# Attention by transposed scores, with the maxima as contraction rows, and projections in chunks of 512 tokens

## What was changed

The projections run in 4 chunks of 512 tokens: all of w_k, w_v and w_q is loaded whole at the start, x comes in four buffers, and the turning of the next chunk's tokens stands between this chunk's k and v matmuls. ScalarE makes the projections' copies. GpSimd issues the weight conversion right behind the three weights and five memsets.

Attention takes 4 units of 512 queries by 16 heads. Scores are made twice. Once as queries by keys, in four banks of 512 columns, for VectorE's maxima alone, two heads ahead. Once transposed, as keys by queries: the negated maxima (as two bf16 rows, a value and its remainder) are turned by TensorE and copied by ScalarE into rows 64 and 65 of the head's q operand, beside rows of ones in its k operand, so that the contraction over 66 rows gives the score minus the maximum. ScalarE's exponential of that is the stationary operand of the product with v directly; v has a 65th column of ones that gives the row sum. VectorE divides and writes the result, and adds x, loaded a second time, later. Each head's operands kA (64x2048) and qA (64x512) are brought by DMA from kF and qF, two heads in advance.

```diff
+        def tensor_scores_turned(t, hd, tq):
+            n = st_unit(hd, tq)
+            if tq == 0:
+                t.wait_ge(kq_in[hd % 2], 32 * (hd // 2 + 1))
+                t.wait_ge(st_read, nm_unit(hd) + 1)
+            if n >= NST:
+                t.wait_ge(st_read, n - NST + 1)
+            t.matmul(st_ps[n % NST][:, :], kA[hd % 2][0:66, tq * 128:(tq + 1) * 128],
+                     qA[hd % 2][0:66, :], start=True, stop=True).then_inc(st_mm, 1)
...
+        def tensor_values(t, hd, tq):
...
+            for j in range(4):
+                ins = t.matmul(av4[:, j, :], PT[n % NP][:, j * 128:(j + 1) * 128], vA[:, tq, h, :],
+                               start=(tq == 0 and j == 0), stop=(tq == 15 and j == 3))
...
         def tensor_attention(t):
+            for hd in range(NHD + 1):
+                for s in range(16):
+                    tensor_scores(t, hd + 2, s)
+                    if hd < NHD:
+                        if s == NM_SLOT and hd + 1 < NHD:
+                            tensor_turn_maxima(t, hd + 1)
+                        tensor_scores_turned(t, hd, s)
+                    for back, tq in AV_SLOTS[s]:
+                        if 0 <= hd - back < NHD:
+                            tensor_values(t, hd - back, tq)
...
+        def vector_max(v, hd, f):
+            n = hd * 16 + f
+            v.wait_ge(s_mm, n + 1)
+            col = (hd % 3) * 16 + f
+            v.reduce_max(nmx[:, col:col + 1], smx[n % 4][:, :], AX.X, negate=True).then_inc(s_max, 1)
...
+        def scalar_exp(s, hd, tq):
+            n, p = st_unit(hd, tq), hd * 16 + tq
+            s.wait_ge(st_mm, n + 1)
+            if p >= NP:
+                s.wait_ge(av_mm, p - NP + 1)
+            s.activation(PT[p % NP][:, :], st_ps[n % NST][:, :], AF.Exp).then_inc(st_read, 1)
...
+        def gpsimd_projection_weights(g):
...
+            for wn in "kvq":
+                for hf in range(2):
+                    g.dma_start(out=w_sb[wn][:, hf * 4096:(hf + 1) * 4096].rearrange(
+                                    "p (kc f) -> p kc f", kc=4),
+                                in_=w_of[wn][hf * 512:(hf + 1) * 512, :].rearrange(
+                                    "(kc p) f -> p kc f", p=128)).then_inc(w_in[wn], 16)
...
         def gpsimd_constants(g):
-            g.wait_ge(at_add, NU * 8)
-            g.wait_ge(pts_s, NU * 32)
+            g.wait_ge(x_added, TC)
             g.dma_start(out=rw_sb[:, :].rearrange("p (kc e) -> p kc e", kc=8),
                         in_=rw_d.rearrange("(kc p) e -> p kc e", p=128)).then_inc(rw_in, 16)
...
+            for hd in range(2, NHD):
+                s.wait_ge(st_mm, st_unit(hd - 2, 15) + 1)
+                sync_head_operands(s, hd)
...
+        def sync_head_operands(s, hd):
+            u, h = hd // 16, hd % 16
+            c, hb = h // 2, (h % 2) * 64
+            s.dma_start(out=kA[hd % 2][0:64, :],
+                        in_=kF[hb:hb + 64, c * 2048:(c + 1) * 2048]).then_inc(kq_in[hd % 2], 16)
+            s.dma_start(out=qA[hd % 2][0:64, :],
+                        in_=qF[hb:hb + 64, c * 2048 + u * 512: c * 2048 + (u + 1) * 512]
+                        ).then_inc(kq_in[hd % 2], 16)
```

More of the change, by code:

```diff
@@ L18 @@
 DC = D // 128
-NU = 8
+NU = 4
+NHD = NU * H
 N_CORES = 8
@@ L26 @@
 NU_ALL = NB * 8 * G
[L27 to L32, removed]
+NP = 10
+NST = 3
+AV_SLOTS = [[(1, 12), (1, 13)], [(1, 14)], [(1, 15)], [], [], [],
+            [(0, 0), (0, 1)], [(0, 2)], [(0, 3), (0, 4)], [(0, 5)], [(0, 6)], [(0, 7)],
+            [(0, 8)], [(0, 9)], [(0, 10)], [(0, 11)]]
+NM_SLOT = 9
 def build_nc():
@@ L62, in sem @@
             return E(nc.semaphore(name))
-        x_in = sem("x_in")
-        slab_in = [sem(f"slab_in{i}") for i in range(2)]
+        x_in = [sem(f"x_in{i}") for i in range(4)]
+        w_in = {wn: sem(f"w{wn}_in") for wn in "kvq"}
+        kq_in = [sem(f"kq_in{i}") for i in range(2)]
+        xa_in = [sem(f"xa_in{i}") for i in range(4)]
         const_in = sem("const_in")
@@ L91, in build_nc @@
         proj_evict = sem("proj_evict")
+        ones_done = sem("ones_done")
         s_mm = sem("s_mm")
         s_max = sem("s_max")
[L95 to L99, removed]
+        nm_ready = sem("nm_ready")
+        st_mm = sem("st_mm")
+        st_read = sem("st_read")
         av_mm = sem("av_mm")
-        at_copy = sem("at_copy")
-        at_tp = sem("at_tp")
-        at_add = sem("at_add")
+        av_norm = sem("av_norm")
+        x_added = sem("x_added")
         zero_done = sem("zero_done")
@@ L149, in build_nc @@
         lnt = at("lnt", 0.4375, [128, 12], F32)
-        nmax = at("nmax", 0.5, [128, 20], F32)
-        dens = at("dens", 0.59375, [128, 20], F32)
-        recips = at("recips", 0.6875, [128, 8], F32)
+        st1 = at("st1", 0.5, [128, 8], F32)
+        nmx = at("nmx", 0.5625, [128, 48], F32)
+        nm4 = at("nm4", 0.75, [128, 4], F32)
+        rcp = at("rcp", 0.78125, [128, 4], F32)
+        w_sb = {wn: at(f"w{wn}", 1 + 16 * i, [128, DC * 1024], BF16) for i, wn in enumerate("kvq")}
+        xq = [at(f"xq{i}", 49 + 4 * i, [128, 1024], F32) for i in range(4)]
+        xlnC = [at(f"xlnC{i}", 186 + 8 * i, [128, DC * 512], BF16) for i in range(2)]
+        xtmp = at("xtmp", 202, [128, 2 * 1024], BF16)
+        io_a = at("io_a", 206, [128, 128], F32)
+        io_b = at("io_b", 206.5, [128, 128], F32)
         xr = at("xr", 1, [128, TC * 1024], F32)
         kF = at("kF", 65, [128, DC * 2048], BF16)
[L156 to L166, removed]
+        qF = at("qF", 97, [128, DC * 2048], BF16)
+        vA = at("vA", 129, [128, TC, H, 65], BF16)
+        kA = [at(f"kA{i}", 162 + 4 * i, [128, 2048], BF16) for i in range(2)]
+        qA = [at(f"qA{i}", 170 + i, [128, 512], BF16) for i in range(2)]
+        PT = [at(f"PT{i}", 172 + i, [128, 512], BF16) for i in range(NP)]
+        nmz = [at(f"nmz{i}", 182 + i, [128, 4, 66], BF16) for i in range(2)]
+        xa = [at(f"xa{i}", 186 + 4 * i, [128, 1024], F32) for i in range(4)]
+        zero = at("zero", 184, [128, 512], BF16)
         xnF = at("xnF", 65, [128, DC * 2048], BF16)
@@ L214, in build_nc @@
             P = ph.enter_context
-            S5 = [P(nc.psum_tensor(f"S5_{i}", [128, 512], F32)) for i in range(5)]
-            PT2 = [P(nc.psum_tensor(f"PT2_{i}", [128, 1024], BF16)) for i in range(2)]
-            av_ps = P(nc.psum_tensor("avps", [128, 256], F32))
+            smx = [P(nc.psum_tensor(f"smx{i}", [128, 512], F32)) for i in range(4)]
+            st_ps = [P(nc.psum_tensor(f"stps{i}", [128, 512], F32)) for i in range(NST)]
+            av_ps = P(nc.psum_tensor("avps", [128, 512], F32))
         with ExitStack() as ph:
@@ L228, in over_experts, with st_unit, nm_unit, tensor_turn_tokens @@
             return a.unsqueeze(2).to_broadcast([128, TC, 8])
[L232 to L242, removed]
+        av4 = av_ps[:, 0:260].rearrange("p (j d) -> p j d", d=65)
+        def st_unit(hd, t):
+            return 1 + hd * 17 + t + (t >= NM_SLOT and hd + 1 < NHD)
+        def nm_unit(hd):
+            return 0 if hd == 0 else 1 + (hd - 1) * 17 + NM_SLOT
+        def tensor_turn_tokens(t, cc):
+            for i in range(4):
+                tc = cc * 4 + i
                 t.wait_ge(ln1_norm, tc + 1)
@@ L252, in tensor_norm_and_projections @@
[L252 to L275, removed]
@@ L290, in tensor_transpose_probs @@
[L290 to L310, removed]
@@ L312, in tensor_values @@
[L312 to L327, removed]
-            ins.then_inc(av_mm, 1)
[L329 to L334, removed]
@@ L336, in tensor_attention, with tensor_norm_and_projections @@
-        def tensor_attention(t):
[L337 to L351, removed]
-                        if pend:
-                            tensor_transpose_probs(t, u, i, 3)
-                    elif pend:
-                        for fp in range(4):
-                            tensor_transpose_probs(t, u, i, fp)
-                    if i >= 3 and i % 2 == 1:
-                        tensor_values(t, u, i)
+        def tensor_norm_and_projections(t):
+            t.wait_ge(ident_done, 1)
+            tensor_turn_tokens(t, 0)
+            for cc in range(4):
+                xc = xlnC[cc % 2]
+                t.wait_ge(ln1_evict, cc * 4 + 4)
+                for wi, wn in enumerate("kvq"):
+                    if cc == 0:
+                        t.wait_ge(w_in[wn], 32)
+                    for r in range(8):
+                        g = (cc * 3 + wi) * 8 + r
+                        if g >= 4:
+                            t.wait_ge(proj_evict, g - 3)
+                        for kc in range(DC):
+                            if wn == "v":
+                                tt, dh = r // 2, r % 2
+                                ins = t.matmul(
+                                    pj_ps[g % 4][:, :],
+                                    xc[:, kc * 512 + tt * 128: kc * 512 + (tt + 1) * 128],
+                                    w_sb["v"][:, kc * 1024 + dh * 512: kc * 1024 + (dh + 1) * 512],
```

(195 more changed lines are left out.)

181 lines of the change are left out of this document (31 added, 150 removed).

## The computation

```python
x = x + attn(layernorm(x))          # q, k, v = ln @ w_Q, ln @ w_K, ln @ w_V
#   scores = q k^T / 8 ; probs = softmax(scores) ; attn = probs v
xn = layernorm(x) * gamma + beta
logits = xn @ router_w ; topv, topi = top_k(softmax(logits), 2)
out = sum_e comb[:, e] * swiglu(xn, gate_up_w[e], down_w[e])
out = out + swiglu(xn, shared_gate_up_w, shared_down_w)
return x + out
```

## The kernel as it stood

| | |
|---|---|
| time, median of 3 runs | 4873.78 us (4871.77 to 5014.61) |
| the profiled execution's own time | 4877.21 us |
| its span on the slowest core | 4875.7 us (cores: 4832.5 to 4875.7) |
| busy, share of the span | PE 74%, DVE 40%, ACT 31%, POOL 10% |
| x landed (16 tiles, 8.4 MB), in the chain | 12.27 us to 36.73 us (24.46 us) |
| first exponential of attention shown in the chain | 317.09 us |
| mean DMA share, 0 to 122 us / 122 to 244 us | 0.59 / 0.24 |
| layer norm and normalisation after attention, in the chain | 2409.80 us to 2492.02 us |
| chain of waits, share of the span | PE 59%, DVE 13%, ACT 11%, issue 8%, DVE's queue 6% |

### Its profile

How to read it: one execution, slowest core, us unless ns; L and a number is a source line. 1 busy time by engine, 2 the same in 40 slices (tenths; PEclk the granted TensorE clock), 3 DMA queues, 4 the chain that set the end, 5 groups by cost and what they waited for, 6 DMA issues and landing times.

```text
span 4875.7 us, 58865 instructions; the slowest of 8 cores (4832.5 to 4875.7 us)
## 1 busy us (share of the span) xinstructions
PE 3622.4 (74%) x19808; PEld 1866.7 (38%) x19808; DVE 1935.4 (40%) x4752; ACT 1491.1 (31%) x3221; POOL 485.2 (10%) x532
## 2 busy tenths in 40 slices
PE   1976565565655555656458999999999999999990
PEld 0633333333333333333223444444444444444440
DVE  4445555555555555555553222222221222222213
ACT  0024444444444444444321122222222222222220
POOL 0010000000001000000020111111110111111102
PEclk9975666565566566656669999999999999999995
DMA  5289999999999999990231889989899899898878
GB/s 177 31 92 104 106 93 112 101 104 105 100 110 114 103 106 97 113 106 13 39 92 44 297 296 306 304 298 307 293 310 308 297 308 300 301 308 299 302 259 269
DMA packets 341201, 904.56 MB, mean 186 GB/s; under 512 B 59312, under 2 KB 284080, under 8 KB 305584
## 3 DMA queue, kind: packets, MB, share of 16 engines
q0 software_dynamic: 264800, 817.94, 77.1%
q1 hardware_dynamic: 76112, 82.85, 5.8%
HBM read 1041.27 MB, written 262.67 MB: 267 GB/s over the span
## 4 chain that ended last, share of the span: by engine, by line
PE 59%; DVE 13%; ACT 11%; issue 8%; DVEq 6%; DMA 3%; another core or an unknown queue 1%; SPq 0%; ACTq 0%; POOLq 0%
PE gups L478 26%; PE dnps L458 13%; ACT Pt L786 10%; PE S L285 5%; DVEq L542 4%; DVE nmax L538 4%; PE PT L307 3%; PE avps L323 3%; DVE PTs L564 3%; PE pjps L269 2%; DMA out<-x2c 2%; PE gups L414 2%; PE tp2ps L444 2%; PE dnps L430 1%; PE pjps L262 1%
## 5 line engine op out<-in xcount | busy, mean ns | idle before, releaser
L478 PE MATMUL gups<-gu,xsT 128*128 128x512 bf16 x5888 | 1327.1, 379 | 1.3 <-DVE xr L744 1.3
L786 ACT ACTIVATE Pt<-S,nmax 128x512 bf16<-128x512 f32 x1024 | 690.2, 686 | 1297.4 <-DVE nmax L546 1297.4
L285 PE MATMUL S<-kF,qF 64*128 64x512 bf16 x1024 | 509.3, 532 | 537.8 <-ACT Pt L786 515.5
L478 PEld LDWEIGHTS gups<-gu,xsT 128*128 128x128 bf16 x5888 | 562.4, 98 | 620.4 <-issue 1.7
L750 DVE TENSOR_SCALAR gcl<-gups 128x512 bf16<-128x512 f32 x368 | 254.5, 692 | 1192.3 <-PE gups L478 1192.3
L307 PE MATMUL PT<-ident,Pt 128*128 128x128 bf16 x4096 | 493.7, 295 | 260.1 <-DVE PTs L564 249.2
L458 PE MATMUL dnps<-dn,hT 128*128 128x512 bf16 x2944 | 642.8, 379 | 40.2 <-ACT hT L841 40.2
L538 DVE TENSOR_REDUCE nmax<-S 128x1 f32<-128x512 f32 x1024 | 655.3, 683 | 2.4 <-issue 1.4
L307 PEld LDWEIGHTS PT<-ident,Pt 128*128 128x128 bf16 x4096 | 370.2, 134 | 479.0 <-issue 478.2
L841 ACT COPY hT<-tp2ps 128x512 bf16<-128x512 bf16 x368 | 215.7, 586 | 1003.7 <-PE tp2ps L444 1003.7
L458 PEld LDWEIGHTS dnps<-dn,hT 128*128 128x128 bf16 x2944 | 284.6, 98 | 383.7 <-issue 46.9
(11 more groups left out here) (131 smaller groups left out, 1962.6 us busy)
## 6 DMA issues: line engine op xcount, KB each, us to landing
wgu<-guw POOLq DMA_DIRECT2D x128, 1024.0 KB, 76.1
wdn<-dnw POOLq DMA_DIRECT2D x32, 2048.0 KB, 78.9
ys<-y SPq DMA_DIRECT2D x46, 512.0 KB
xs<-zero SPq DMA_DIRECT2D x23, 512.0 KB, 7.3
xr<-x SPq DMA_DIRECT2D x16, 512.0 KB, 16.5
x<-xr SPq DMA_DIRECT2D x16, 512.0 KB, 2.6
x2c<-x SPq DMA_DIRECT2D x16, 512.0 KB, 5.3
out<-x2c SPq DMA_DIRECT2D x16, 512.0 KB, 7.2
```

Of the source, the lines that this page charges most:

```text
L285: t.matmul(S5[s % 5][:, :], qF[hb:hb + 64, c * 2048 + t1c * 128: c * 2048 + (t1c + 1) * 128], kF[hb:hb + 64, c * 2048 + q * 512: c * 2048 ...
L478: ins = t.matmul(gup_ps[(2 * u + gu) % 4][:, :], xsT[b % 2][:, kc, tile * 128:(tile + 1) * 128], gu_sb[n % 3][:, kc * 1024 + gu * 512: kc ...
L786: s.activation(Pt[pbuf][:, q * 512:(q + 1) * 512], S5[n % 5][:, :], AF.Exp, bias=nmax[:, b + 4:b + 5], accum_out=dens[:, b + q:b + q + 1]) ...
```

## Timing with the edit

Run time went down by 6.8%.

| | before | after |
|---|---|---|
| time, median of all runs | 4877.48 us | 4663.84 us (4556.27 to 4878.31, 4 runs) |
| time as a ratio of before | 1 | 0.9323, 95% interval 0.9238 to 0.9408 |
| profiled execution, span on its slowest core | 4875.7 us | 4554.7 us |

Two of the four runs were disturbed (one die's cores were slower at a lower granted clock), so the ratio rests on the other two, 4556.27 and 4562.82 us, and what is compared further on are undisturbed runs. The forecast was 4,520 us, 4,410 to 4,610.

The account below looks back on a forecast made before the run. The prediction took the DMA conversion of the expert weights as the new bound: ending near 2,135 us, plus 220 us to the blocks and 2,165 us to the end, it gave 4,520 us, range 4,410 to 4,610.

Parts of the forecast that it names:

- blocks to the end: From the start of the expert blocks to the kernel's end: 4,875.7 - 2,710.6 = 2,165 us, forecast to stay unchanged.
- conversion would set the end: Expert-weight conversion, ending near 2,135 us, was to become the bound in place of attention, shortened from 2,100 to 830 us.
- Conversion starts near 15 us: GpSimd loads all projection weights at once, so weight conversion was to be issued from near 15 us instead of 272.66 us.
- Early traffic and new loads share the conversion's engines: During conversion: early DMA traffic adds 101 us, 29 MB of head operands and x about 86 us, to its 1,933 us.
- The 80 us of normalisation can be done before, leaving 220: Between the constants' issue and the blocks: 80 us of normalisation move ahead, so 300 us become 220.
- A head takes about 13 us, attention 830 us: In attention: 16 maxima at 683 ns plus small ones make 13 us a head, 64 heads 830 us instead of 2,100.
- The strongest way to be slower: In attention: operand loads wait, a head takes 34 us, attention ends near 2,430 us, about 4,820 us total; slower 0.02.
- The range: Whole kernel's time: 4,410 to 4,610 us around the forecast of 4,520 us; faster by over 2% given 0.94.

## Looking back

### Why the prediction was right, and where it was not

**The main cause: the bound moved from attention to the DMA conversion of the expert weights, which did not get shorter.** Before, attention ended at about 2,411 us and conversion at about 2,206, so attention released what follows. After the change attention ended at 1,630 us, 780 us sooner, but GpSimd could issue the router's weights only at 2,148 us, when the last lot of the conversion had landed: 263 us of the 780 show, and the other 520 are TensorE's wait for those weights (521 us in one row of the page). The forecast rested on this and gave 4,520 us; the profiled run took 4556.27. Of the 321 us that the profiled execution's span is shorter, 263 are this earlier release, 49 the work between release and blocks (251 us in place of 300), and 9 the blocks to the end.

That the conversion sets the end is shown, not only argued. With every transposed score made twice attention ended 422 us later and the time did not grow (4604.28 us beside 4643.4 us for the changed kernel on the same chip). With score products over 128 rows, two heads mixed, attention ended 553 us sooner and the ratio to the kernel before stayed (0.9338, with the wide interval of 0.9078 to 0.9599, and 0.9323). With a quarter of the conversion left out the time fell by 538 us, to 4105.6, at unchanged attention (end at 1,634 us).

Point by point, the forecast's terms and the slowest core's trace:

| term | forecast | measured |
|---|---|---|
| conversion's first issue | 15 us | 68.5 us |
| from there to the issue of the router's weights | 1,933 + 101 + 86 = 2,120 us | 2,147.7 - 68.5 = 2,079 us |
| from there to the blocks | 220 us | 2,398.5 - 2,147.7 = 251 us |
| blocks to the end | 2,165 us | 4,554.7 - 2,398.5 = 2,156 us |
| sum | 4,520 us | 4,554.7 us |

That conversion would set the end was worked out beforehand; that the sum came within 35 us is in part luck, since the terms are off by +54, -41, +31 and -9 us and partly cancel.

- *Conversion starts near 15 us.* Mis-sized by 54 us. GpSimd issued the projections' weights by 7 us and then stood still for 56 us before its first memset; the last of those weights landed 53 us after their issue (median of two), so the drain (an instruction by which an engine waits for its own earlier work) ahead of that memset plausibly waited for them. The same is seen once more: behind the loads of the router's and the shared expert's weights, the last of which landed 30.9 us after its issue, GpSimd stood 29 us at a drain. No run took a drain away, so this cause is not shown. The late start costs less than it seems: with the conversion begun some 150 us later than in the changed kernel on the same chip, its stretch shrank by 73 us on average over the cores and the time grew by about 50.
- *Early traffic and new loads share the conversion's engines and lengthen its 1,933 us by 101 + 86.* Right in kind, and wrong in both sizes. The slowest core's 160 conversions took 2,079 us, but that core is core 1, while the slowest one before, from which the 1,933 us were read, was core 5, whose conversion was the shortest of the eight. On core 1 the conversion of the kernel before was already longer: it began at 274.96 us, its last lot was issued at 2,148.93 us, 88 us later than on core 5, and the DMA share fell to 0.38 between 2,260 and 2,270 us, so it took some 1,989 us. Core for core the conversion grew by some 60 to 130 us, on core 1 by 90, where 187 were added (and part of the 101 lay before the late start); that the base was 56 us too short for this core made up for more than half of the excess. How much of the 90 us is the other loads, no run shows apart. The Trainium skill, "DMA: Bandwidth & Descriptors", section "Issuing engines are not separate DMA queues", says that DMAs of all issuing engines run on the same 16 engines and interleave; the trace agrees, since the head operands issued by SyncE landed in 8.7 us (median) in the middle of a DMA share near 1.00, beside GpSimd's conversions, and the conversion grew longer.
- *The 80 us of normalisation can be done before, leaving 220.* Mis-sized by 31 us. The normalisation did move ahead, but it had hidden two things. The transposes and the router's products ran tile by tile beside it, and now wait for the router's weights and stand alone: from the weights' issue at 2,147.7 us to the last of these products at 2,172.9 us, 25 us. And VectorE takes up the router's scores only at 2,183.8 us, 11 us after that, because it waits for a constant of GpSimd's (`<-POOL upper`) that stands behind the 29 us at the drain told above; before, this constant was ready at 2,457 us, ahead of the end of the normalisation at 2,492, and VectorE took up the scores at 2,495 us.
- *A head takes about 13 us, attention 830 us.* This step failed, and cost nothing, since attention had slack. It took 1,344 us, from the first transposed score at 286.9 us to 1,630.5, 21.0 us for each of 64 heads. I took VectorE's 16 maxima for the pace and left TensorE's own work out of the head's price, although I had noted TensorE's low clock in the attention before (0.61 in the windows of the earlier trace rows, which I called half). TensorE was busy all through the stage (495.74 of 500 us) at a granted clock of 0.50, and VectorE waited 649 us for its scores. With both score products over 128 rows, where the clock was 0.95, attention took 797 us (280.5 to 1,077.8), 12.5 us a head: the pace that I had forecast was reached only near the full clock.
- *The strongest way to be slower, operand loads that wait in the full DMA engines until a head takes 34 us.* It did not come about: they held TensorE up for 57.4 us in all, 53.2 of them ahead of the first head.
- *The range.* In the first comparison 4556.27 and 4562.82 us lay within 4,410 to 4,610 us. On another chip the unaltered changed kernel took 4643.4 us (4611.93 to 4657.25), outside the range: of the 100 us by which its profiled span is longer, 81 are the later release of the router's weights, with a conversion of 2,159 us in place of 2,079. A range for a DMA-bound stage has to allow for that.

The part that stayed unrealised has a second cause beside the conversion's length: the router's and the shared expert's weights were loaded behind it. Issued ahead of the last two experts' conversion they let that work run beside it, and the blocks began at 2,244 us in place of 2,399, for 4422.66 us; a kernel with the loads in their old place took 4566.41 us on the same chip.

### What to carry to other kernels

When two streams run side by side, the profile before already holds the price of speeding up one of them: find when the other one ends (here 2,206 us against 2,411) and work out the sum from there; a stage that is made 780 us shorter gains only the distance to the next stream's end, less what that stream loses by being shared. Read that end on every core, not only on the slowest, since another core may be the slowest afterwards (the conversion took 1,933 to some 1,990 us on the eight cores of one execution). Then look at what is issued behind the long stream in program order, since it moves with that stream's end and not with its own inputs.

### What was not expected of the hardware

**A TensorE that is always busy was granted half its clock.** In attention after the change TensorE was busy 495.74 of 500 us and the clock stood at 0.50, the 1.2 GHz level, for 1,300 us; the 1,024 scores that one run made twice added 422 us, 0.41 us for 512 columns. The windows of the kernel after show the fall (length, busy us of PE, PEld, DVE, ACT and POOL, PEclk, DMA share, GB/s): the projections, with 128 rows, end at 213 us at a busy share of 1.00, 64-row scores follow at busy shares of 0.78 and 0.90, and the clock, 1.00 before, is 0.76 and then 0.50; it stays at 0.50 to the end of attention, also where TensorE is busy all the time again.

```profile
200.00:210.00 10.00, 10.00 (x48) 4.55 (x47) 0.00 (x0) 3.42 (x6) 0.00 (x0) 1.00 1.02 124
...
215.00:220.00 5.00, 3.91 (x9) 0.87 (x9) 5.00 (x9) 0.00 (x0) 0.00 (x0) 0.76 1.15 177
220.00:225.00 5.00, 4.51 (x8) 0.71 (x7) 4.75 (x11) 0.00 (x0) 0.00 (x0) 0.50 1.06 168
```

With 64 and 66 rows replaced by 128 the clock was 0.95 at a busy share of only 78% (389.08 of 500 us), and a head fell from 21.0 to 12.5 us. The share is lower because the same number of matmuls took less time, and the values multiplied were others too, so that the rows alone are the cause is likely and not shown. The Trainium skill, "TensorE: Matmul & The Clock Gate", Part 1, section "What's actually happening", says that the granted rate goes by how busy TensorE has been; in attention the busy time of the profile does not tell it, since there the run that was busy throughout had the lower clock.

**The same conversion takes a different time on each core and chip.** From the first issue to the release of the router's weights it took 2,024 to 2,079 us on the eight cores of the first profile (weights released at 2,092 to 2,148 us), and 2,065 to 2,159 us on those of a profile on another chip, with the same program.
